# A vision tower with a long convolution and a mixture of experts: K multiplied in two column ranges, tables loaded behind the image gathers, and eight register loads ahead of the block loop

**Profile.** How to read it: one execution, slowest core, us unless ns; L and a number is a source line. 1 busy time by engine, 2 the same in 40 slices (tenths; PEclk the granted TensorE clock), 3 DMA queues, 4 the chain that set the end, 5 groups by cost and what they waited for, 6 DMA issues and landing times.

```text
span 333.5 us, 7370 instructions
## 1 busy us (share of the span) xinstructions
PE 282.4 (85%) x2480; PEld 219.0 (66%) x2480; DVE 227.0 (68%) x518; ACT 176.5 (53%) x271; POOL 173.6 (52%) x149
## 2 busy tenths in 40 slices
PE   0295999799999998148798999999999999999950
PEld 0295858695555655147576788888878888877840
DVE  3899998759979956999898944444455544544430
ACT  5899975245243477920688744444444444444420
POOL 4777777202020336205377666666666667666431
PEclk9996569799999999757999999999999999999995
DMA  6878276600055503663995223232332323322200
GB/s 187 278 159 326 70 256 222 242 2 0 3 169 162 143 24 104 183 198 87 326 343 112 31 41 52 42 51 44 52 50 36 43 43 46 53 42 26 23 0 0
DMA packets 22960, 35.59 MB, mean 107 GB/s; under 512 B 5206, under 2 KB 16332, under 8 KB 22926
## 3 DMA queue, kind: packets, MB, share of 16 engines
q1 hardware_dynamic: 13262, 26.77, 25.1%
q0 software_dynamic: 8960, 7.25, 14.1%
q10 hardware_dynamic: 704, 1.10, 1.0%
HBM read 29.52 MB, written 7.16 MB: 110 GB/s over the span
## 4 chain that ended last, share of the span: by engine, by line
PE 72%; ACT 9%; DMA 7%; DVE 6%; issue 3%; SPq 1%; POOL 1%; POOLq 0%; DVEq 0%
PE ps L1620 19%; PE ps L1635 11%; PE ps L1643 7%; PE ps L1533 6%; PE ps L1487 6%; PE ps L1630 6%; ACT wroom L678 2%; ACT wroom L689 2%; PE ps L1612 2%; DMA sroom<-x_rows,idx 2%; DMA sroom<-a_imag 2%; DMA out<-sroom,idx 2%; PE ps L1377 2%; DMA uroom<-w_proj 1%; PE ps L1452 1%
## 5 line engine op out<-in xcount | busy, mean ns | idle before, releaser
L638 POOL DMA_INDIRECT out<-sroom,idx x40 | 64.3, 1607 | 50.9 <-DVE sroom L1319 29.7
L1620 PE MATMUL ps<-wroom,sroom 128*128 x400 | 71.6, 326 | 3.6 <-issue 2.7
L1326 DVE SCALAR_TENSOR_TENSOR sroom<-ps,wsc,sroom 128x768 f16<-128x768 f32 x40 | 40.7, 1016 | 37.5 <-ACT sroom L890 37.5
L890 ACT ACTIVATE sroom<-ps,wsc 128x768 f16<-128x768 f32 x40 | 36.0, 901 | 50.3 <-PE ps L1643 50.3
L629 POOL DMA_INDIRECT sroom<-x_rows,idx x40 | 46.4, 1161 | 29.8 <-DVE idx L1294 17.9
L886 ACT ACTIVATE sroom<-ps,wsc 128x768 f32<-128x768 f32 x40 | 36.1, 902 | 42.4 <-PE ps L1620 42.4
L1620 PEld LDWEIGHTS ps<-wroom,sroom 128*128 128x128 f16 x400 | 38.3, 98 | 26.5 <-issue 5.4
L1635 PE MATMUL ps<-wroom,sroom 128*128 x480 | 46.5, 247 | 0.2 <-DVE sroom L1326 0.2
L605 POOL TENSOR_TENSOR rstd<-veps,mhalf 128x2 f32<-128x2 f32 (+3 forms) x11 | 10.4, 944 | 56.5 <-DVE veps L1016 56.5
L598 POOL DMA_INDIRECT sroom<-px,id_sb x32 | 34.6, 1081 | 9.8 <-issue 9.8
L1635 PEld LDWEIGHTS ps<-wroom,sroom 128*128 128x128 f16 x480 | 37.3, 97 | 3.4 <-issue 0.5
(11 more groups left out here) (275 smaller groups left out, 480.1 us busy)
## 6 DMA issues: line engine op xcount, KB each, us to landing
stage<-w_fc SPq DMA_DIRECT2D x5, 512.0 KB, 4.4
stage<-w_proj SPq DMA_DIRECT2D x5, 512.0 KB, 5.4
stage<-w_proj SPq DMA_DIRECT2D x4, 576.0 KB, 5.4
uroom<-w_fc SPq DMA_DIRECT2D x4, 512.0 KB, 5.9
uroom<-w_proj SPq DMA_DIRECT2D x4, 512.0 KB, 4.9
x_rows<-sroom SPq DMA_DIRECT2D x2, 800.0 KB
sroom<-w_fc SPq DMA_DIRECT2D x4, 384.0 KB, 4.6
sroom<-w_fc SPq DMA_DIRECT2D x8, 192.0 KB, 4.7
```

The source lines that it names most:

```text
L638: nc.gpsimd.indirect_dma_start(out_rows, bass.IndirectOffsetOnAxis(ap=idx[:, i:i + 1].bitcast(U32), axis=0), o_sb[:, i % O_RING, :], None, ...
L890: nc.scalar.activation(hh[:, par].rearrange("p (k n) -> p k n", k=2), ps[:, 2:4, 0:H // 2], ACT.Copy, scale=h_scale).then_inc(hh_ready, 1)
L1326: v.scalar_tensor_tensor(out=hl[:, par].rearrange("p (k n) -> p k n", k=2), in0=ps[:, 2:4, 0:H // 2], scalar=h_scale, in1=hh[:, par].rearr ...
L1620: ins = mm(ps[:, half, 0:H // 2], lhsT=x3[:, par, x * P:(x + 1) * P], rhs=fc16[:, bass.ds(e * H + (w * N_FC + half * (H // 2)), H // 2)], ...
```

**Starting point.**

| what | value |
|---|---|
| median of 3 runs | 335.48 us (333.14 to 336.66) |
| profiled execution, its own time | 335.33 us |
| its span | 333.5 us |
| TensorE busy | 282.4 us, 85% of the span |
| VectorE busy | 227.0 us, 68% |
| ScalarE busy | 176.5 us, 53% |
| share of the chain that ended last | TensorE 72%, ScalarE 9%, DMA 7%, VectorE 6% |
| VectorE idle ahead of the level addition at L1026, 51.8 to 52.8 us | 1.04 us |
| last bound product of TensorE ahead of K, end | 59.63 us |
| granted TensorE clock from 58 to 62 / 62 to 67 / 67 to 72 us | 0.99 / 0.67 / 1.00 |
| first block's rows turned, start | 156.25 us |

**Task.**

```python
h = tokens(x)                                   # three patch levels in Hilbert order, fused: (8, 256, 192)
h = concat([cls_tok, h], axis=1)                # (8, 257, 192)
# long convolution along the sequence, K[d, l] = Re sum_n C*B_bar * exp(delta*A*l)
u = layernorm(h)
h = h + irfft(rfft(u, 2L) * rfft(K, 2L))[:, :L]
# mixture of experts: 8 experts, 2 per row, hidden 768
x = layernorm(h)
p, i = top_k(softmax(x @ w_gate), 2)
h = h + sum_k (p_k / sum p) * (gelu(x @ w_fc[i_k]) @ w_proj[i_k])
```

**Modification.** The product that finishes `xtab` is split by columns: the first 144 columns (36 of the 48 groups) and the last 48. VectorE's order becomes: the last columns of the first two parts, the level addition, the first columns of all four parts, the last columns of the other two. TensorE waits for six of the eight pieces ahead of group 0 and for all eight at group 36. The reduction of K's product (`kd`) moves ahead of the statistics of the first half of `h`. The loads of the Fourier tables `fwd` and `inv`, and of the gate weights behind them on the same queue, wait until the second half of the image rows has landed. And TensorE loads the unit counts of blocks 0 to 7 into eight registers ahead of the first block, where before each was loaded at its block.

```diff
+FIRST_GROUPS = 36
...
                 bound_load(n)
+            sp.wait_ge(raw0_in[1], 16 * GP)
             sp.dma_start(fwd[:, :, :], t["fwd"]).then_inc(four_in, 16)
             sp.dma_start(inv[:, :, :], t["inv"]).then_inc(four_in, 16)
...
-            def part_done(k):
+            def part_done(k, cols):
                 dve.wait_ge(xenv_ready, k + 1)
                 dve.wait_ge(xsin_ready, k + 1)
-                v.tensor_tensor(xtab[:, k * XP:(k + 1) * XP], xtab[:, k * XP:(k + 1) * XP], xe[k],
-                                ALU.mult).then_inc(xtab_ready, 1)
+                part = xtab[:, k * XP:(k + 1) * XP, cols]
+                v.tensor_tensor(part, part, xe[k][:, :, cols], ALU.mult).then_inc(xtab_ready, 1)
+
+            first_cols, last_cols = slice(0, CG * FIRST_GROUPS), slice(CG * FIRST_GROUPS, D)
...
             v.tensor_copy(z_shared[ROW0:P, :], ps[ROW0:P, 6, 0:D]).then_inc(zs_sb, 1)
+            part_done(0, last_cols)
+            part_done(1, last_cols)
             dve.wait_ge(zs_sb, 1)
...
-            part_done(0)
-            part_done(1)
-            part_done(2)
-            part_done(3)
-
+            for k in range(4):
+                part_done(k, first_cols)
+            part_done(2, last_cols)
+            part_done(3, last_cols)
+
+            dve.wait_ge(kps_ready, 1)
+            k_all = pf[:, 2048:2048 + D * TB].rearrange("p (g a c) -> p g a c", c=CG, a=TA)
+            own.link(v.tensor_scalar(kd, k_all[:, :, :, 0], C["cmask"][:, 0:1], None, ALU.mult))
+            for c in range(1, CG - 1):
+                own.link(v.scalar_tensor_tensor(out=kd, in0=k_all[:, :, :, c], scalar=C["cmask"][:, c:c + 1], in1=kd,
+                                                op0=ALU.mult, op1=ALU.add))
+            v.scalar_tensor_tensor(out=kd, in0=k_all[:, :, :, CG - 1], scalar=C["cmask"][:, CG - 1:CG], in1=kd,
+                                   op0=ALU.mult, op1=ALU.add).then_inc(ksb_ready, 1)
             for b in range(B):
                 dve.wait_ge(h_sb, b // 2 + 1)
                 own.inc(v.bn_stats(stats[:, b], h[:, 0, b]))
...
             half_root = root("half")
-            dve.wait_ge(kps_ready, 1)
...
-            pe.wait_ge(xtab_ready, 4)
+            pe.wait_ge(xtab_ready, 6)
             pe.wait_ge(zs_sb, 1)
             for g in range(NG):
+                if g == FIRST_GROUPS:
+                    pe.wait_ge(xtab_ready, 8)
                 rows, at = TA * (g % 4), 2048 + (g // 4) * P
...
             pe.wait_ge(expert_ready, 1)
             pe.wait_ge(idx_ready, 1)
 
+            units_of_block = [pe.value_load(blk_units[0:1, i:i + 1], min_val=3, max_val=UNITS) for i in range(NE)]
+
             def units_of_expert(i):
 
                 if i < NE:
-                    pe.wait_ge(piece_low, pe.value_load(blk_units[0:1, i:i + 1], min_val=3, max_val=UNITS))
+                    pe.wait_ge(piece_low, units_of_block[i])
                     pe.sem_inc(expert_here, 1)
```

**Outcome.** The kernel needs nearly the same time, 0.42% more.

The changed kernel took 336.39 us (median of 22 runs, 335.28 to 337.66), the kernel before 334.93 us (22 runs, 332.52 to 336.66). The ratio is 1.0042, 95% interval 1.0027 to 1.0057: slower by about 1.4 us, where 4.2 us less had been forecast. The profiled execution of the changed kernel has a span of 333.8 us and took 335.62 us.

The account below looks back on a forecast made before the run. TensorE was taken to wait for VectorE at the X table and to be the bound in the block loop. 335.5 - 1.7 (K earlier) - 2.7 (stalls) + 0.2 (early loads) = 331.3 us, range 329.0 to 333.8.

Parts of the forecast that it names:

- The price of the early loads: Ahead of the first block: eight loads up to 0.3 us each, mostly inside the 1.6 us gather wait; at most 0.5 us back.
- The clock ahead of block 0: At block 0's start: the prediction has no term for TensorE's granted clock there.
- The stalls of the first eight blocks: Block loop: TensorE's issue stalls ahead of the up projection, 2.7 us in 7 places, counted as a 2.7 us gain.
- K by columns: X table and K: four wide pieces end at 59.7, K starts there, 1.7 us earlier, later work moves up; 1.7 us gain.
- The sum: Whole kernel: 335.5 - 1.7 - 2.7 + 0.2 = 331.3 us.
- strongest rival: Image rows or reduction undo the first gain, eight 0.64 us loads stand 3.5 us beyond the gather wait: 336.3 us; no own chance.
- within 1%: Whole kernel: outcome class for a time within 1% of no change, chance 0.36.

**Why the prediction was wrong.**

The forecast was 331.3 us, 4.2 us below the 335.5 it started from; the kernel took 336.39 us, where the kernel before took 334.93. The main cause is that eight register loads in a row, ahead of the first block, hold TensorE's instruction stream about 0.65 us each, and nothing covers them. With these loads alone added to the kernel before, it took 337.98 us against 334.88; with the rest of the change alone (the column split, the moved reduction, the later tables), 333.39; with eight more loads on top of the change, 341.03.

- **The price of the early loads: this step failed.** The forecast put eight loads at up to 0.3 us each, mostly inside the 1.6 us wait for the second gather, so 0.5 us at most, and 0.2 went into the sum. It gives no reason for the 0.3, and by its own figures eight of them less 1.6 would be 0.8 us. In a row each load took 0.62 to 0.67 us. The way from the row indices, which release the gathers of the block loop, to block 0's up projection went from 5.29 to 9.94 us, 4.65 us more; the wait for the second gather, 1.6 us, is gone in return, and 3.0 us remain. The stall before a block with two loads was 0.4 us on average, but that is what is left where matmuls are queued: with six matmuls of 0.50 us behind each load, the wait for the next load was only 0.16 to 0.26 us.
- **The clock ahead of block 0: put at nothing.** TensorE idled 5.21 us, its granted clock was then at the lower level, and block 0's up projection took 3.12 us and not 1.80. With six filling matmuls (results unused) behind each load, block 0 began as late, the clock stayed at the higher level, and the kernel stood 1.5 us below the change by the ratios; its way from block 0 to block 8 was 1.4 us shorter. The Trainium skill, "TensorE: Matmul & The Clock Gate", Part 1, says that the array runs at the lower of two levels by default and that activity releases it; the profile agrees, with 0.50 granted from 156 to 162 us behind the idle stretch and 1.00 there in the kernel before.
- **The stalls of the first eight blocks: right in kind, about half in size.** The forecast was 2.7 us in seven places, and they are gone. With the clock kept high by filling matmuls, the way from block 0 to block 8 fell from 35.71 to 32.73 us. That is 3.0 us, though the stalls and the wait for the second gather together were 4.3: two other waits came in their place, 0.8 us for ScalarE and 0.7 us for VectorE. With the gather wait (1.6) set against the loads, 1.4 us are left for the stalls.
- **K by columns: the number right, in part by luck.** The forecast was 1.7 us, all from K's earlier start (61.48 to 59.7 is 1.8), with K itself unchanged at 4.49 us. The column split, the moved reduction and the later tables alone gained 1.6 us by the ratio (0.6 to 2.5), but the profiles show a gain that is made up otherwise. How much earlier K starts hangs on the clock at 41 us, which the change does not touch. Where it was low, VectorE has the 1.04 us wait that the two narrow pieces were to fill: K started at 61.48 us without the split and at 59.96 and 60.41 with it, 1.1 to 1.5 us earlier. Where it was high, VectorE has no such wait, and the narrow pieces (1.03 us) put off the level addition: K started at 60.44 without the split and at 59.85 to 60.30 with it, 0.1 to 0.6 us earlier. And K took 2.83 us in all six profiles with the split, but 4.49 and 4.22 us in the two without, where the granted clock from 60 to 70 us was 0.83 and not 1.00: 1.4 to 1.7 us that the forecast did not have. About 0.5 us was lost again between K and the row indices, 0.24 of it as a new wait ahead of the first transform; beyond that, the image rows, the reduction, the statistics and the tables came in time. Why the clock holds during K is not shown: these three edits were never run apart.
- **The sum.** By the runs this part gained 1.6 us. From the row indices to block 8 the change lost 3.0 us: 4.65 for the later start, less 3.0 for the stalls and the gather wait, and 1.4 for the slower clock. These three terms add up by construction, since the last two are both read against the kernel with filling matmuls. The check is that they fit the runs: 3.0 less 1.6 against a measured 1.4. The two single profiles, before and after, show a larger gain ahead of the loop, 2.74 us; the profiles with the split have the row indices 2.3 to 2.7 us earlier where the clock at 41 us was low, and 1.0 to 1.5 us earlier where it was high.

The forecast named the right danger as its strongest rival: eight loads of 0.64 us standing 3.5 us beyond the gather wait, at 336.3 us. That is the number measured, but partly for another reason. The rival let the first part's gain go and kept the stalls' gain whole; in fact the first part's gain was kept, half of the stalls' was, and the fallen clock took as much as that half. The outcome, 0.4% slower, lies in the forecast's class "within 1%", which had 36 chances in 100. The 0.64 us is the longest stall of the kernel before, and the forecast used it for its rival only.

Not tried: loading the counts where TensorE's queue is long, one at a time a few blocks ahead. Seven loads behind block 0's up projection brought 334.0 us, no better than leaving the early loads out (333.39).

**What to carry to other kernels.**

Before taking a register load out of a loop and putting all of them at its head, ask what covers them at the head. In the loop a load mostly hides behind queued matmuls, and the stall seen there is only the rest; at the head, with the queue drained, each stands in full (here 0.65 us), and the idle engine may then start at the slower clock, as it did here behind 5.2 us of idling and, with four loads, behind 1.9 us. Price such a move by the period of loads in a row, not by the stall of one load in a busy stream.

**What the runs showed of the hardware.**

- A TensorE register load from SBUF costs 0.62 to 0.67 us of its instruction stream, in proportion to their number (4, 8 and 16 loads), and matmuls queued ahead of it run on meanwhile: six matmuls (0.50 us) behind each load left the start of block 0's rows at 158.63 us against 158.34. The Trainium skill, "Perfetto Trace Analysis", section "Sequencer-only Instruction (DRAIN, etc)", says that the sequencer takes up its next instruction only after it has executed the present one and pushed its semaphore update; if a register load counts among these, the proportion agrees, but no run here tells the parts of the 0.65 us.
- The granted clock of code that the change does not touch differs between profiles. The four f32 matmuls of the level 1 projection at 41 us took 3.67 us in the profile of the kernel before and 1.93 us in that of the kernel before with the eight early loads added, whose code up to there is the same. The row indices were ready 1.3 us earlier in the second of these, so two single profiles overstate or hide a gain of this size: 2.74 us at the row indices between the profiles before and after, 1.6 us by the runs without the early loads. The Trainium skill, "TensorE: Matmul & The Clock Gate", Part 1, calls the onset at a kernel's start "run-variable"; here the same shows in the middle of a kernel.
- Which idle stretch is followed by the lower clock can't be read from its length alone. K's 96 matmuls took 4.49 us behind 1.85 us of idling, and with four early loads block 0's up projection took 3.20 us, not 1.80, behind 1.92 us of idling ahead of its rows. But in the changed kernel the 16 matmuls from 54.73 us took 2.84 us behind 2.74 us of idling, against 2.81 us in the kernel before, where TensorE had not idled.
- Whether holding back the 1 MB of Fourier tables speeds the last gather is not shown. Its rows landed 4.7 us after its issue ended in the kernel before (58.87 to 63.59 us) and 1.5 us in the changed one (59.37 to 60.83), but 2.1 us with only the early loads added (59.48 to 61.58), where the tables are not held back, and 2.5 us with everything but the early loads (59.86 to 62.38), where they are.
